# Two states in one scan block: 64x32 tiles for fill and state sum, and steps of 512 columns

### What does this kernel compute?

```python
def block(x):
    x = x + 0.5 * ffn(layernorm(x))          # both operands quantised to FP6 in blocks of 32
    x = x + mixer(layernorm(x))
    return x + 0.5 * ffn(layernorm(x))

def mixer(x):                                # x: 16 x 512 x 256
    BC = x @ W_in + b_in
    Bm, Cm = BC[..., :16], BC[..., 16:]
    dt = clip(softplus((x @ W_dt1 + b_dt1) @ W_dt2 + b_dt2), 1e-7, 1e6)
    tmp = A * dt[..., None]
    A_bar = exp(tmp)
    B_barX = expm1(tmp) / tmp * dt[..., None] * Bm[:, :, None, :] * x[..., None]
    h = scan over the 512 rows of h = A_bar * h + B_barX
    return sum(h * Cm[:, :, None, :], -1) + D * x
```

### Which lines change?

A scan block held one half of the channels (128) of one state; now its 128 partitions hold 64 channels of two states, a quarter of the partitions for each 32 channels of one state. A batch is then 32 steps of 512 columns (8 pairs of states by 4 parts of the channels) where it was 16 states of 2 x 512 columns. The fill writes each drive bank by 64x32 tiles, 32 products per step, for one row half in the step itself and for the other in the step behind, and each fill step waits for the one before it. The state sum contracts 64 partitions that hold both states of 32 channels, with 64x32 tiles. Four drive banks, eight decays and twelve states of 512 columns rotate. dt is clipped into one buffer, from which eight DMAs lay each channel in the two places of its partitions; C is spread by four DMAs per group to 32 partitions each. The tables of places have new numbers in units of steps.

```diff
-DECAYS = 4
-STATES = 6
-DECAY_LEAD = 2
-LAG = 3
 C_GROUP = 4
 SPAN = Q + 1
+PARTS = DM // Q
+PAIRS = NSTATE // 2
+STEPS = PAIRS * PARTS
+GROUP_STEPS = C_GROUP // 2 * PARTS
+DRIVES = 4
+DECAYS = 8
+DECAY_LEAD = 4
+STATES = 3 * PARTS
+LAG = 2
 
...
-        dt_sb = sb("dt_sb", [P, 2, HALVES, SEQ])
+        dt_whole = sb("dt_whole", [P, HALVES, SEQ])
+        dt_twice = sb("dt_twice", [P, 2, PARTS, SEQ])
...
-        decay = sb("decay", [P, DECAYS, HALVES, SEQ])
-        state = sb("state", [P, STATES, HALVES, SEQ])
-        c_sb = sb("c_sb", [P, 2, C_GROUP, SEQ])
-
-        drive = [ctx.enter_context(nc.psum_tensor(f"drive{i}", [P, HALVES, SEQ], f32)) for i in range(2)]
+        decay = sb("decay", [P, DECAYS, SEQ])
+        state = sb("state", [P, STATES, SEQ])
+        c_sb = sb("c_sb", [P, 2, C_GROUP // 2, SEQ])
+
+        drive = [bank(f"drive{i}") for i in range(DRIVES)]
...
+        def group_filled(c, g):
+
+            return STEPS * (c - 1) + GROUP_STEPS * (g + 1) + 1 if c > 0 else 0
+
...
             def spread_c(c, g):
 
                 k = c * (NSTATE // C_GROUP) + g
-                wait(sp, products, C_GROUP * (k - 1))
-                sp.dma_start(c_sb[:, k % 2], c_rows[c % 2, g * C_GROUP:(g + 1) * C_GROUP, :]
-                             .partition_broadcast(P)).then_inc(c_spread[k % 2], 16)
+                wait(sp, products, GROUP_STEPS * (k - 1))
+                rows = c_rows[c % 2, g * C_GROUP:(g + 1) * C_GROUP, :].rearrange("(m s) t -> s m t", s=2)
+                for r in range(2):
+                    for i in range(2):
+                        sp.dma_start(c_sb[quarter(2 * r + i), k % 2], rows[i].partition_broadcast(E)
+                                     ).then_inc(c_spread[k % 2], 16)
+
+            def copy_dt(c):
+
+                for r in range(2):
+                    after(sp, (f"soft{r}", c))
+                wait(sp, decay_ready, STEPS * (c - 1))
+                for r in range(2):
+                    for i in range(2):
+                        for k in range(2):
+                            sp.dma_start(dt_twice[quarter(2 * r + i), c % 2, k:PARTS:2, :], dt_whole[quarter(2 * r + k)]
+                                         ).then_inc(dt_copied, 16)
 
...
-            def product(b, n):
-
-                at = NSTATE * b + n
-                pool.wait_ge(scanned, 2 * at + 2)
-                k = at // C_GROUP
-                pool.wait_ge(c_spread[k % 2], 16 * (k // 2 + 1))
-                nc.gpsimd.tensor_tensor(state[:, at % STATES], state[:, at % STATES],
-                                        c_sb[:, k % 2, n % C_GROUP].unsqueeze(1)
-                                        .broadcast_to([P, HALVES, SEQ]), ALU.mult).then_inc(products, 1)
+            def product(step):
+
+                pair = step // PARTS
+                g = pair // (C_GROUP // 2)
+                pool.wait_ge(scanned, step + 1)
+                pool.wait_ge(c_spread[g % 2], C_COPIES * (g // 2 + 1))
+                nc.gpsimd.tensor_tensor(state[:, step % STATES], state[:, step % STATES],
+                                        c_sb[:, g % 2, pair % (C_GROUP // 2)], ALU.mult).then_inc(products, 1)
 
...
-            def decays(at):
-                b, n, i = at // NSTATE, at % NSTATE, at % DECAYS
-                if n == 0:
-                    after(act, ("soft0", b))
-                    after(act, ("soft1", b))
-                wait(act, scanned, 2 * (at + 1 - DECAYS))
-                for k in range(HALVES):
-                    nc.scalar.activation(decay[:, i, k], dt_sb[:, b % 2, k], ACT.Exp,
-                                         scale=a_sb[:, k, n:n + 1]).then_inc(decay_ready, 1)
+            def decays(step):
+
+                b, part, m = step // STEPS, step % PARTS, step % STEPS // PARTS
+                if step % STEPS == 0:
+                    act.wait_ge(dt_copied, DT_COPIES * (b + 1))
+                wait(act, scanned, step + 1 - DECAYS)
+                nc.scalar.activation(decay[:, step % DECAYS], dt_twice[:, b % 2, part], ACT.Exp,
+                                     scale=a_pair[:, part, m:m + 1]).then_inc(decay_ready, 1)
 
...
-                link(nc.vector.reciprocal(inv_a[:, :, :], a_sb[:, :, :]), DVE_BIAS_PARTS + 1)
-                link(nc.vector.tensor_tensor(ident_q[:, :], ident[:, 0:Q], ident[:, Q:P], ALU.add), DVE_BIAS_PARTS + 2)
+                nc.vector.reciprocal(inv_a[:, :, :], a_sb[:, :, :]).then_inc(setup_dve, 1)
+                for k in range(4):
+                    nc.vector.tensor_copy(a_pair[quarter(k)], a_parts[quarter(k), :, k % 2:NSTATE:2]).then_inc(setup_dve, 1)
+                dve.wait_ge(setup_dve, DVE_BIAS_PARTS + 5)
+                nc.vector.reciprocal(inv_a_pair[:, :, :], a_pair[:, :, :]).then_inc(setup_dve, 1)
+                link(nc.vector.tensor_tensor(ident_q[:, :], ident[:, 0:Q], ident[:, Q:P], ALU.add), DVE_BIAS_PARTS + 7)
...
             def clip_dt(c):
+                wait(dve, dt_copied, DT_COPIES * c)
                 for k in range(HALVES):
                     s, before = SCRATCH[(f"soft{k}", c)]
                     dve.wait_ge(scratch_filled[s], before + 1)
-                    nc.vector.tensor_scalar(dt_sb[:, c % 2, k], scratch[s][:, :], 1e-7, 1e6, ALU.max,
+                    nc.vector.tensor_scalar(dt_whole[:, k], scratch[s][:, :], 1e-7, 1e6, ALU.max,
                                             ALU.min).then_inc(scratch_drained[s], 1)
...
-            def scan(at):
-                i, s = at % DECAYS, at % STATES
-                dve.wait_ge(drive_filled, at + 1)
-                wait(dve, reduced, at + 1 - STATES)
-                for k in range(HALVES):
-                    dve.wait_ge(decay_ready, 2 * at + k + 1)
-                    nc.vector.tensor_tensor_scan(state[:, s, k], drive[at % 2][:, k], decay[:, i, k], 0.0,
-                                                 ALU.add, ALU.mult).then_inc(scanned, 1)
+            def scan(step):
+
+                dve.wait_ge(fill_steps, step + 2)
+                if step % PARTS == 0:
+                    wait(dve, reduced, (step - STATES) // PARTS + 1)
+                dve.wait_ge(decay_ready, step + 1)
+                nc.vector.tensor_tensor_scan(state[:, step % STATES], drive[step % DRIVES][:, :],
+                                             decay[:, step % DECAYS], 0.0, ALU.add, ALU.mult).then_inc(scanned, 1)
 
...
-            def fill(at, phase):
-
-                c, n, i = at // NSTATE, at % NSTATE, at % 2
-                g, m = n // C_GROUP, n % C_GROUP
-                if phase == 0:
-                    builds = TILES if g < 1 else TILES * C_GROUP
-                    pe.wait_ge(step_ready[g], builds * (c + 1))
-                    wait(pe, scanned, 2 * (at - 1))
-                else:
-                    pe.wait_ge(first_half_done, at + 1)
+            def fill_step(step):
+
+                wait(pe, fill_steps, step)
+                wait(pe, scanned, step + 1 - DRIVES)
                 for j in range(TILES):
                     for r in range(2):
-                        width = SPAN if 2 * j + r < 2 * TILES - 1 else Q
-                        for h in range(2):
-                            k = r ^ h ^ phase
-                            low = (2 * j + r) * Q
-                            last = nc.tensor.matmul(drive[i][half(h), k, low:low + width],
-                                                    z[half(r), c % 2, j, h * P + k * Q:h * P + (k + 1) * Q],
-                                                    step_in[half(r), g, j, m, 0:width],
-                                                    start=phase == 0 and j == 0, stop=phase == 1,
+                        to = step - r
+                        if not 0 <= to < STEPS * BATCHES:
+                            continue
+                        c, part, m = to // STEPS, to % PARTS, to % STEPS // PARTS
+                        g = 2 * m // C_GROUP
+                        if j == 0 and r == 0:
+                            pe.wait_ge(step_ready[g], (TILES if g < 1 else TILES * C_GROUP) * (c + 1))
+                        low = (2 * j + r) * Q
+                        width = SPAN if low + SPAN <= SEQ else Q
+                        for k in range(4):
+                            channel = k // 2 * P + part * E
+                            last = nc.tensor.matmul(drive[to % DRIVES][quarter(k), low:low + width],
+                                                    z[half(r), c % 2, j, channel:channel + E],
+                                                    step_in[half(r), g, j, (2 * m + k % 2) % C_GROUP, 0:width],
+                                                    start=r == 0 and j == 0, stop=r == 1 and j == TILES - 1,
                                                     skip_group_check=True)
-                last.then_inc(first_half_done if phase == 0 else drive_filled, 1)
-
-            def reduce(at):
-
-                c, n, s = at // NSTATE, at % NSTATE, at % STATES
-                if n == 0:
```

(94 more changed lines are left out.)

180 lines of the change are left out of this document (94 added, 86 removed).

### What did one profiled run look like?

The page is one execution under the profiler, slowest core; times in us unless marked ns, Lnnn a source line. Parts: engine busy times, 40 slices in busy tenths (PEclk is TensorE's granted clock), DMA queues, the critical chain, the costliest instruction groups (busy, mean ns, idle before and its releaser), DMA issues.

```text
span 1101.9 us, 46741 instructions
## 1 busy us (share of the span) xinstructions
PE 963.7 (87%) x20737; PEld 622.5 (56%) x20737; DVE 864.2 (78%) x1207; ACT 795.4 (72%) x1831; POOL 786.0 (71%) x628
## 2 busy tenths in 40 slices
PE   7869888979989897998989899898979989898886
PEld 6645555646555564655556465554646555564555
DVE  6248797978789697978969787897978789697973
ACT  2468886986868698786869868686977868687721
POOL 2227878687867768786786878678687867769880
PEclk8888999998989899998989989899999989899999
DMA  2202221321214132221413212132322213122211
GB/s 60 97 2 80 77 87 74 118 79 60 99 41 129 67 120 79 65 94 41 133 65 119 78 62 98 41 119 78 119 79 72 87 41 127 51 101 79 98 41 39
DMA packets 28573, 87.99 MB, mean 80 GB/s; under 512 B 3090, under 2 KB 19924, under 8 KB 20180
## 3 DMA queue, kind: packets, MB, share of 16 engines
q1 hardware_dynamic: 28372, 85.00, 22.1%
HBM read 76.07 MB, written 8.91 MB: 77 GB/s over the span
## 4 chain that ended last, share of the span: by engine, by line
PE 41%; DVE 32%; ACT 16%; issue 10%; POOL 0%; DMA 0%; DVEq 0%; POOLq 0%; ACTq 0%
DVE state L827 17%; PE drive L1040 13%; PE y_acc L1055 11%; ACT decay L582 5%; ACT step_in L572 4%; PE scratch L939 3%; DVE np_stats L747 3%; PE scratch L922 3%; DVE scratch L687 3%; PE scratch L1009 2%; PE scratch L983 2%; DVE x L791 2%; DVE f_code L696 2%; ACT f_rows L510 2%; DVE n_stats L747 2%
## 5 line engine op out<-in xcount | busy, mean ns | idle before, releaser
L427 POOL TENSOR_TENSOR state<-state,c_sb 128x1024 f32<-128x1024 f32 x256 | 602.6, 2367 | 170.3 <-DVE state L827 148.0
L827 DVE TENSOR_TENSOR_SCAN state<-drive,decay 128x512 f32<-128x512 f32 x512 | 590.5, 1204 | 104.4 <-PE drive L1040 102.5
L1040 PEld LDWEIGHTS drive<-step_in,z 64*64 64x64 f32 x16384 | 330.3, 141 | 266.9 <-issue 191.0
L1040 PE MATMUL drive<-step_in,z 64*64 64x65 f32 (+1 forms) x16384 | 351.7, 227 | 35.4 <-DVE state L827 33.0
L582 ACT ACTIVATE decay<-dt_sb,a_sb 128x512 f32<-128x512 f32 x512 | 335.2, 711 | 13.6 <-DVE dt_sb L809 7.1
L1055 PE MATMUL y_acc<-state,diag_inv_a 64*64 64x512 f32 x2048 | 285.4, 627 | 1.2 <-POOL state L427 0.6
L572 ACT ACTIVATE step_in<-diff,bc_rows 128x65 f32<-128x65 f32 x768 | 200.7, 338 | 1.3 <-PE drive L1040 1.3
L527 ACT ACTIVATE f_deqT<-scratch 128x512 f32<-128x512 f32 x64 | 35.0, 595 | 179.5 <-PE scratch L922 179.5
L939 PE MATMUL scratch<-w_ffnT,f_deqT 128*128 128x256 f32 x512 | 132.4, 403 | 0.0
L939 PEld LDWEIGHTS scratch<-w_ffnT,f_deqT 128*128 128x128 f32 x512 | 95.1, 196 | 26.5 <-issue 15.5
L392 POOL TENSOR_TENSOR f_rows<-f_code,f_scale 128x1024 f32<-128x1024 fp8e4 x31 | 59.2, 1910 | 67.9 <-DVE f_code L696 67.9
(11 more groups left out here) (112 smaller groups left out, 860.1 us busy)
## 6 DMA issues: line engine op xcount, KB each, us to landing
c_sb<-c_rows SPq DMA_DIRECT2D x64, 1024.0 KB, 5.3
x_in<-x SPq DMA_DIRECT2D x16, 512.0 KB, 6.6
out<-x SPq DMA_DIRECT2D x16, 512.0 KB, 3.7
c_rows<-ch_sb SPq DMA_DIRECT2D x16, 32.0 KB, 2.2
w_rows<-weight SPq DMA_DIRECT2D x1, 256.0 KB, 4.2
bias_raw<-bias SPq DMA_DIRECT2D x1, 128.0 KB, 4.4
w_ch<-W_dt SPq DMA_DIRECT2D x1, 64.0 KB
w_dt<-W_dt SPq DMA_DIRECT2D x1, 64.0 KB
```

The costliest lines, as they stand in the source:

```text
L427: nc.gpsimd.tensor_tensor(state[:, at % STATES], state[:, at % STATES], c_sb[:, k % 2, n % C_GROUP].unsqueeze(1) .broadcast_to([P, HALVES, ...
L827: nc.vector.tensor_tensor_scan(state[:, s, k], drive[at % 2][:, k], decay[:, i, k], 0.0, ALU.add, ALU.mult).then_inc(scanned, 1)
L1040: last = nc.tensor.matmul(drive[i][half(h), k, low:low + width], z[half(r), c % 2, j, h * P + k * Q:h * P + (k + 1) * Q], step_in[half(r), ...
```

### How fast was the old version?

| | before |
|---|---|
| median of 3 runs | 1101.74 us (1101.29 to 1103.37) |
| the profiled execution, timed | 1103.72 us |
| span of the profile | 1101.9 us |
| mean granted TensorE clock | 0.945 of 2.4 GHz |
| busy: TensorE / weight loads | 963.7 us (87%) / 622.5 us (56%) |
| busy: VectorE / ScalarE / GpSimd | 864.2 (78%) / 795.4 (72%) / 786.0 us (71%) |
| matmul instructions | 20737 |
| chain that ended last | PE 41%, DVE 32%, ACT 16%, issue 10% |
| C spread by DMA | 64 transfers of 1024 KB, 5.3 us to landing |

### Faster or slower?

The changed kernel took 1290.01 us (1276.91 to 1302.35, 4 runs) against 1102.55 us (1101.29 to 1105.8, 4 runs) for the kernel before. The ratio is 1.166, 95% interval 1.156 to 1.175: 187 us slower. One of the four runs of the changed kernel (1302.35 us) was in a slower state of the chip; the ratio goes by the others.

What follows compares the result with a forecast made beforehand. No engine is full: VectorE's scans set the pace in states without other work, TensorE falls behind with FFN or projection work. Some 40 us net of 110 us saved in the state sum gives 1062 us, range 1000 to 1250.

Steps and rivals of the forecast that it cites:

- the cost of a fill instruction: TensorE's fill: 128 instructions per state instead of 64, starting every 7.3 ns instead of 14.5, so still 0.93 us.
- a pause of 0.43 us: TensorE's fill: a weight load behind a wait came 0.43 us after the last fill matmul had started.
- The rival that the prediction named: TensorE's fill matmuls can't start faster than 14.5 ns: 0.93 us per step, 238 us more, total near 1240 us; slower 0.40.
- The wait of each fill step for the last one: TensorE's fill: some 90 us over 14 uncovered steps times 16 batches, but in steps where VectorE sets the pace.
- The transfers: DMA copies: halved C copies and new dt copies roughly cancel; no size in us given.
- Eight tiles stream the state sum twice as fast: TensorE's state sum: 0.86 us falls to 0.43 us per state, 110 us less of TensorE over 256 states.
- the gain that was forecast: Whole kernel: some 40 us net of the 110 us saved on TensorE's state sum, giving 1062 us.

### Why was the prediction wrong?

The forecast was 1062 us (range 1000 to 1250), faster; measured were 1290 us, slower by 187.

**The main cause is the number of TensorE's instructions.** The change cuts the fill into 64x32 products, 32768 matmul instructions instead of 16384, each with a weight load, and TensorE can't be given them fast enough: it stands still at distances of whole blocks of 256 instructions, each time until 1.2 to 1.6 us after a packet of instructions has landed. With the number alone halved, by letting one product cover two blocks of columns with the same tiles, the same streamed columns, the same waits and the same transfers, the changed kernel took 1072.2 us instead of 1290.0, and of 150 such standstills (176 us) 8 were left (6 us).

The loss came by two ways, which the profile shows about equal. TensorE's busy time rose from 963.7 to 1057.5 us, with the fill's up from 351.7 to 515.8 and the state sum's down from 285.4 to 187.3. Its idle time rose from 138.2 to 233.6 us. In the changed kernel 161.2 us stand before fill matmuls without any wait to explain them, 1.8 us before; earlier waits for VectorE, in which TensorE had been ahead, went away in exchange.

**The step that failed: the cost of a fill instruction.** The prediction put it at 7.3 ns, half of the 14.5 ns of the kernel before, so that a state's fill would stay at 0.93 us. In a burst of 64 it was 9.4 ns in the mean, over two steps with the pause between them 13.4 (1.71 us for 128), and even where the pause was taken away 12.7 (1.63 us for 128). A state's fill took 1.71 us. Half of 14.5 ns would do if streaming alone set the pace; with 130 columns to a product, the same streamed columns took 0.47 us per step, which is the forecast 0.93 us a state. With twice the instructions a step took 0.58 us, before any standstill. What sets the pace inside a burst isn't shown. The evidence used was eight weight loads starting within 0.07 us. A burst of eight doesn't show what 128 in a row can be given: in the changed kernel too the first loads start fastest, and the mean over 64 is 9.4 ns. The other size taken from there, a pause of 0.43 us behind a wait for the last fill, was counted from the first matmul of the sum and not from the last of the fill; in the changed kernel the pause between the last load of a step and the first of the next is 0.34 us.

**What the prediction had nothing for: idle stretches in the midst of a burst.** They are up to 3.1 us long, 142 times before the fill, 161.2 us. 150 of TensorE's 186 idle stretches over 0.2 us lie whole multiples of 256 of its instructions apart, and each of these ends 1.2 to 1.6 us after the landing of an instruction packet (16,384 bytes; 293 packets, 164 before). The packets start 3.3 us apart at the least and 3.8 in the median, and a fill uses up 256 instructions in 1.71 us. The reading of this is that TensorE had used up one packet before the next was ready. No run changed the fetching of instructions alone, and what keeps the packets 3.3 us apart is open. The number of instructions decides: with the fill in half as many products the idle time before it that no wait explains fell to 39.3 us (two blocks in one product) and 33.9 us (64x64 tiles), and in the kernel before with nothing but its fill cut into 64x32 products it rose from 1.8 to 113.3 us, and the time to 1368.5 us. That kernel also pays for changes of the tile size between fill and sum.

**The rival that the prediction named pointed the right way, by another mechanism.** It said that matmul instructions might not start faster than one in 14.5 ns and gave 1240 us and a chance of 0.40. There is no such floor: they started every 9.4 ns in a burst and every 12.7 to 13.4 ns over two steps. That its time was only 50 us too low is in part luck, for it had no idle stretches in it.

**The wait of each fill step for the last one** was judged nearly free. It is no main cause: with the second row half two steps behind, so that no step waits for the one just issued, the time was 1339.5 us and not lower, and two steps took 1.63 us instead of 1.71. Since that kernel also fills one bank less ahead, the wait's own worth isn't settled.

**The transfers** were said to cancel. Without the copies of dt and with C spread for the first batch only the kernel took 1250.5 us. So all of them together, also the spread of C that was there before, cost up to 40 us, and whether the new ones cancel isn't shown; 142.4 us of the gaps stayed.

**What held.** Eight tiles stream the state sum twice as fast: the next fill starts 0.88 us after the sum of two states (606.33 to 607.21 us in the trace), where the sum of one state took 0.86 us. And the gain that was forecast exists once the instructions are few enough: with the fill in 64x64 products, all else of the change kept, the kernel took 1066.8 us, ratio 0.968 (0.966 to 0.970).

The Trainium skill bears on this in "TensorEngine Tiling (Array Packing)", section Instruction Overhead: each matmul has about 60 cycles of overhead, and the tiling factor shouldn't be taken from a dimension that is already small. The advice agrees with this case in what came of it: products that stream only 64 or 65 columns were cut once more, from 64 weight columns to 32. No run here measures the 60 cycles. The Trainium skill says in "TensorE: Matmul & The Clock Gate", section "Wait — 56ns, not 53.3ns?", that starts never come closer than about 25 ns; here they came 14.5 ns apart across four tiles and 9.4 ns apart across eight, and the measurement decides.

### What carries over to other kernels?

Before cutting a product into smaller tiles, count the instructions: smaller tiles shorten the streaming only. Once the streaming of one instruction takes no longer than the supply of the next, more tiles gain nothing, and long bursts run dry. Here 256 instructions came every 3.3 us at best. Cut the products with many columns (here the state sum, 512 columns, which gained 98 us of busy time), and leave those with few (the fill, 65) or give them more columns each. The sign to look for is idle time in the midst of a burst that no wait explains and that comes back after equal counts of instructions.

### What did the runs show of the hardware?

- Starts of fill matmuls, each with a weight load, in 64x32 tiles: 9.4 ns apart in the mean in a burst of 64; 11.3 ns in one of 128 (the second row half two steps behind) and 9.8 ns in one of 125 (the kernel before with its fill cut: 1.32 - 0.11 us).
- TensorE's instructions come in packets of 16,384 bytes, 256 instructions each: 293 packets for 74,999 instructions, 164 for 41,973 in the kernel before. Packets started 3.3 us apart at the least in the changed kernel. With 18.47 MB of data moved instead of 68.27 the least was 3.3 us too, and 142 of the standstills at distances of whole blocks of 256 stayed (153 us, 150 of them and 176 us before).
- A change of tile size between neighbours costs TensorE time: from a fill of 64 matmuls to the next sum it took 0.79 us with unequal tiles and 0.58 with equal ones, and from the sum to the next fill 1.02 us instead of 0.86. The 1.02 us come back in the changed kernel with its fill in 64x64 products, and 0.86 us where fill and sum are both in 64x32 tiles (two blocks in one product). The Trainium skill says in "TensorEngine Tiling (Array Packing)", section Key Properties, that a change of tiling mode drains TensorE; these rows agree.
- The clock fell behind such a gap. In the changed kernel TensorE idled from 610.7 to 612.95 us, and from 613 us on the granted clock fell to its 1.2 GHz level, 0.50 of 2.4 GHz. With TensorE busy all the time from 613 us, it was back at 1.00 at 617 us. Stretches of 1 us (length, TensorE busy, weight loads, VectorE, ScalarE, GpSimd, granted clock, DMA share, GB/s):

```profile
611.00:612.00 1.00, 0.00 (x0) 0.00 (x0) 0.00 (x0) 1.00 (x3) 0.00 (x0) 1.00 0.37 123
612.00:613.00 1.00, 0.05 (x1) 0.04 (x1) 0.00 (x0) 1.00 (x3) 0.00 (x0) 1.00 0.61 209
613.00:614.00 1.00, 1.00 (x7) 0.69 (x6) 0.45 (x1) 1.00 (x3) 0.68 (x1) 0.77 0.69 254
614.00:615.00 1.00, 1.00 (x72) 0.99 (x76) 1.00 (x2) 0.76 (x2) 0.59 (x1) 0.50 0.75 161
...
617.00:618.00 1.00, 0.58 (x55) 0.41 (x45) 0.96 (x7) 0.00 (x0) 0.00 (x0) 1.00 0.07 23
```

The mean clock fell from 0.945 to 0.908 of 2.4 GHz. That is not the main cause: the run with two blocks in one product had 0.913 and took 1072.2 us. What the lower clock cost in the changed kernel wasn't measured, and since that run has nearly as low a clock without the gaps, they aren't all that lowers it.
